# A graph network on one core: the third layer's transposes moved to DMA, its scans laid out by feature

## The chip, the cores and the metric

The kernel runs on one core of one Trainium2 chip. The metric is device time in microseconds (us), from the launch of the program to its end. The engines of the core work from queues of their own and meet through semaphores: TensorE (PE) multiplies, VectorE (DVE), ScalarE (ACT) and GpSimd (POOL) work on tiles in SBUF, SyncE (SP) issues DMA transfers. [...]

## The reference, cut to what matters

A stack of four graph layers over 12500 nodes and 200000 edges, sorted by destination. The change lies in the third, a tensor product layer:

```python
def _forward(x, edge_src, edge_dst, edge_vec, emb, norm, W1, W2):
    xs = concatenate([x[edge_src, :8], x[edge_dst, :8]], axis=1)
    xv = concatenate([x[edge_src, 8:].reshape(E, 8, 3), x[edge_dst, 8:].reshape(E, 8, 3)], axis=1)
    y1, y2 = _sph(edge_vec)
    h = 2.0 ** 0.5 * relu(emb @ W1 / 10.0 ** 0.5)
    w = (h @ W2 / 16.0 ** 0.5).reshape(E, 7, MUL, MOUT)
    ...
    s_act = TANH_GAIN * tanh(s_out)
    gates = TANH_GAIN * tanh(g_out)
    edge_ftr = concatenate([s_act, (gates[:, :, None] * v_out).reshape(E, 24)], axis=1) * norm[:, None]
    return segment_sum(edge_ftr, edge_dst, num_segments=N)
```

Each edge needs its source's and its destination's row of 32 values, 16 hidden values from its 10 attributes, 48 outputs that are sums of products of hidden values with linear forms of the row, and a sum of all edges with one destination.

## The kernel before

Edges are laid out with 1568 (J) consecutive ones on each of 128 partitions, and the third layer runs over them in 28 chunks (NCH) of 56 columns (JC). A chunk has 14 steps (NG) of 4 columns (G). Buffers of chunks alternate.

The row of an edge in `zin` has 96 values: destination, projections, source, destination, ten attributes, padding. How it is filled: GpSimd gathers the source rows of the next chunk, one indirect DMA for each column, 5 (TAKES) in each of the first 12 steps (L482). SP loads the destination rows, which are there only where a destination begins, into `dst_rows`, and VectorE spreads them with scans over 56 elements, one for each of 32 features, along the columns (L1183, steps 0 to 3; the mark of a begin is in `pen`). VectorE projects on the edge's direction in step 11 (L1472 to L1480).

Then each float is split into three bfloat16 parts, 8 columns (V) at a time: high by ScalarE (L605, `ea<-zin`), the rest by GpSimd (L577), the middle by ScalarE (`ea<-rest`), the low by GpSimd (L584). High and rest are done in one step, middle and low in the next. TensorE transposes the parts of a step's 4 columns, 12 blocks of 128 x 128 (L923), into two banks of PSUM, and ScalarE copies them to `tz` (two copies, L605). TensorE multiplies one step behind: for each column 4 matmuls of 400 columns (L944) and 2 of 384 (L949). Three places of two banks hold the products of the columns; columns 0 and 2 share one. ScalarE takes the relu of the 16 hidden values (L754).

The 768 products of a column with the hidden values, a tile, are made by VectorE for columns 0, 1 and 2 (L1486, `product`) and by ScalarE for column 3, in 16 activations with a scale (L744). VectorE sums over 16, two columns at a time (L1496, `sum_pair`), into `att` or `fetched`. For the chunk before it multiplies with gates and directions (steps 4 to 6, `combine2`, L1447 to L1458), after a tanh by ScalarE in step 2 (L760), and scans the sums of segments, 32 scans over 56 (steps 7 and 8, L1158, marks in `keep`). SP stores the rows.

The order on each engine is that of its `step2`, by hand: VectorE does product 0, the second sum of the step before, products 1 and 2, the first sum, and then what the step has beside. Every engine waits in order.

## Time and profile before

| | us |
|---|---|
| median of 3 runs | 11578.35 |
| lowest, highest | 11568.02, 11596.62 |
| the profiled execution | 11589.63 |
| its span | 11587.8 |

The profile is one execution. Its engines' busy times are unions of instructions; an instruction may begin before the one ahead of it has ended, so that the distance from start to start is a little shorter than the duration. The third layer's loop lies between about 4508 and 7838 us of the span. Rows in the timeline merge neighbouring instructions of one line (x2 is two of them), and brackets show how long the engine was idle before and who released it.

### The profile page before, as it was taken

What the parts mean: (1) busy time and instruction counts of PE and PEld (TensorE: products, weight loads), DVE (VectorE), ACT (ScalarE), POOL (GpSimd) and SP (SyncE); (2) the same over time, 40 slices, a digit from 0 to 9 for tenths busy, and PEclk for the clock granted to TensorE, in tenths of its full rate; (3) what the DMA queues carried; (4) which work ended last, traced back from release to release, by engine and by line L of the source; (5) the groups of instructions that cost most, each with busy time, mean ns of one, the idle gap of its engine ahead of it and who ended that gap; (6) DMA issues with size and microseconds to landing.
All of it is one profiled execution on the core that took longest, in us unless ns stands there. A gap on an engine that the chain in (4) does not pass through costs nothing.

```text
span 11587.8 us, 134976 instructions
## 1 busy us (share of the span) xinstructions
PE 7813.8 (67%) x40912; PEld 4336.1 (37%) x40912; DVE 7190.8 (62%) x12427; ACT 3470.4 (30%) x11176; POOL 8259.0 (71%) x8210
## 2 busy tenths in 40 slices
PE   2289999528888812666666666663877775877772
PEld 2245555314444401333333333331444442444441
DVE  9622332236666643999999999994555552655553
ACT  0034433200000003777777777770000001000000
POOL 6777777577777767767767676746777775777776
PEclk9966666569999956999999999996988885988886
DMA  3135444211111111111111111101111111111111
GB/s 126 16 51 69 62 61 61 36 21 32 31 31 32 34 36 23 24 31 24 30 25 29 26 24 31 24 19 29 30 30 30 30 30 27 30 30 30 30 30 27
DMA packets 909217, 402.55 MB, mean 35 GB/s; under 512 B 752361, under 2 KB 879606, under 8 KB 908525
## 3 DMA queue, kind: packets, MB, share of 16 engines
q1 hardware_dynamic: 658730, 269.24, 10.7%
q0 software_dynamic: 250048, 128.35, 7.8%
q8 instruction: 168, 2.75, 0.1%
q14 instruction: 271, 2.22, 0.1%
HBM read 227.06 MB, written 169.99 MB: 34 GB/s over the span
## 4 chain that ended last, share of the span: by engine, by line
POOL 51%; issue 22%; DVE 15%; PE 5%; ACT 5%; DMA 1%; DVEq 1%; ACTq 0%; POOLq 0%; SPq 0%
POOL zin L482 32%; POOL ea L482 6%; ACT prod L744 4%; POOL fetched L482 4%; DVE prod L1486 3%; DVE att L1496 3%; DVE fetched L1496 3%; PE psum L944 3%; POOL spread L487 3%; POOL dst_rows L482 2%; POOL att L482 2%; POOL qtemp L482 2%; DVE zout L1158 2%; DVE zin L1183 1%; PE psum L949 1%
## 5 line engine op out<-in xcount | busy, mean ns | idle before, releaser
L482 POOL DMA_INDIRECT zin<-table,idx x5432 | 5311.0, 978 | 1695.8 <-issue 1580.6
L887 PE MATMUL psum<-zin,dst_rows 128*128 128x448 bf16 (+1 forms) x17640 | 3715.2, 368 | 1016.9 <-DVE dst_rows L1278 1013.7
L887 PEld LDWEIGHTS psum<-zin,dst_rows 128*128 128x128 bf16 x17640 | 1743.4, 100 | 2728.1 <-DVE dst_rows L1278 1073.1
L944 PE MATMUL psum<-wz,tz 128*128 128x400 bf16 x6272 | 1484.1, 364 | 1131.6 <-DVE prod L1486 1126.9
L638 ACT ACTIVATE dst_rows<-ident,rest 128x128 f32<-128x128 f32 x843 | 337.9, 401 | 4179.4 <-PE psum L878 4179.4
L744 ACT ACTIVATE prod<-psum,hid 128x48 f32<-128x48 f32 x6272 | 1262.2, 391 | 100.8 <-PE psum L949 81.2
L944 PEld LDWEIGHTS psum<-wz,tz 128*128 128x128 bf16 x6272 | 597.6, 104 | 1750.0 <-DVE prod L1486 1262.6
L1486 DVE TENSOR_TENSOR prod<-psum,hid 128x768 f32<-128x768 f32 x1176 | 1082.5, 948 | 224.1 <-ACT hid L754 188.5
L1289 DVE TENSOR_TENSOR hid<-psum,dst_rows 128x448 f32<-128x448 f32 (+1 forms) x840 | 526.3, 627 | 982.7 <-PE psum L887 982.7
L605 ACT ACTIVATE tz<-psum 128x512 bf16<-128x512 bf16 (+4 forms) x1205 | 857.3, 759 | 755.7 <-PE psum L853 411.8
L1278 DVE TENSOR_TENSOR dst_rows<-psum,part_row 128x896 bf16<-128x896 f32 x843 | 909.2, 1078 | 16.7 <-DVE carry L1324 10.0
L482 POOL DMA_INDIRECT ea<-table,src_idx x728 | 688.9, 946 | 221.9 <-issue 221.9
L1317 DVE TENSOR_TENSOR_SCAN zout<-psum,carry,zin 128x56 f32<-128x56 f32 (+1 forms) x1792 | 425.4, 312 | 659.4 <-DMA zin<-table,idx 659.4
L949 PE MATMUL psum<-wz,tz 128*128 128x384 bf16 x3136 | 833.6, 350 | 0.0
L1293 DVE TENSOR_REDUCE zin<-hid 128x32 f32<-128x448 f32 (+1 forms) x840 | 792.9, 944 | 28.8
L867 PEld LDWEIGHTS psum<-w,hid 64*128 64x128 f32 x3136 | 577.1, 274 | 474.2 <-issue 463.7
L1496 DVE TENSOR_REDUCE fetched<-prod 128x96 f32<-128x1536 f32 x392 | 683.0, 1742 | 0.6 <-ACT prod L744 0.6
L1496 DVE TENSOR_REDUCE att<-prod 128x96 f32<-128x1536 f32 x392 | 683.0, 1742 | 0.0
L860 PE MATMUL psum<-tz,w 96*64 96x512 f32 x784 | 644.5, 918 | 0.3 <-ACT tz L605 0.3
L867 PE MATMUL psum<-w,hid 64*128 64x32 f32 x3136 | 622.8, 354 | 0.0
L482 POOL DMA_INDIRECT fetched<-rows,end_idx x500 | 502.2, 1004 | 157.8 <-issue 150.8
L577 POOL TENSOR_TENSOR rest<-zin,ea 128x768 f32<-128x768 f32 x196 | 323.9, 1652 | 368.0 <-ACT ea L605 365.7
(268 smaller groups left out, 7762.3 us busy)
## 6 DMA issues: line engine op xcount, KB each, us to landing
rows<-zout SPq DMA_DIRECT2D x112, 896.0 KB, 3.9
zin<-table,idx POOLq DMA_INDIRECT x5432
rows<-zout SPq DMA_DIRECT2D x28, 952.0 KB, 3.9
spread<-ea SPq DMA_DIRECT2D x33, 784.0 KB
zin<-in_a SPq DMA_DIRECT2D x28, 896.0 KB, 10.7
zin<-spread SPq DMA_DIRECT2D x28, 896.0 KB, 16.8
dst_rows<-spread SPq DMA_DIRECT2D x28, 896.0 KB
ea<-table,src_idx POOLq DMA_INDIRECT x728
```

The lines of the kernel that those rows point to most:

```text
L482: return pool.indirect_dma_start(out=dst, out_offset=None, in_=src, in_offset=bass.IndirectOffsetOnAxis(ap=index, axis=0))
L605: return act.activation(dst, src, ACT.Copy)
L744: ins = act.activation(by_hidden[0][:, :, :, k], by_hidden[1][:, :, :, k], ACT.Copy, scale=hid[:, 0, 48 + k:49 + k])
L860: pe.matmul(bank[2 + g % 2][0:64, :], w01[:, :], tz[0:ZW, g % 2, 0:512], start=True, stop=True).then_inc(sem("hidden0"), 1)
L867: ins = pe.matmul(bank[4 + g % 2][:, j * F:(j + 1) * F], hid[0:64, g % 2, j * P:(j + 1) * P], w02[:, :], start=True, stop=True)
L887: ins = pe.matmul(picked_p[odd][:, 0:n], hot_rows[odd][:, way, :], thirds(k)[third][:, way, :], start=(way == 0 and third == 0), stop=(way ...
L944: ins = pe.matmul(y[:, place[j], 1, 0:NB], rows_[1 + r], wz[q][:, NA + r * NB:NA + (r + 1) * NB], start=(r == 0 and q == 0), stop=(r == 1 ...
L949: ins = pe.matmul(y[:, place[j], 0, 0:NA], rows_[0], wz[q][:, 0:NA], start=(q == 0), stop=(q == 1))
L1278: tt(hot_rows[odd], shown_p[odd].unsqueeze(1).broadcast_to([P, WAYS, P]), part_row[:, :].unsqueeze(2).broadcast_to([P, WAYS, P]), ALU.is_equal
L1293: dve.tensor_reduce(zrow(b, table_w[k])[:, POOLED + r, 0:w], line.rearrange("p v w -> p w v"), AX.X, ALU.add).then_inc(sem(f"chosen_row{k} ...
L1486: tt(prod[:, j].rearrange("p (a o k) -> p a o k", a=2, k=16), y[:, place[j], :, 0:NA].rearrange("p a (o k) -> p a o k", k=16), hid[:, 0, 1 ...
L1496: dve.tensor_reduce(eo[b][:, G * g + 2 * q:G * g + 2 * q + 2, :].rearrange("p j w -> p (j w)"), prod[:, 2 * q:2 * q + 2].rearrange("p j (o ...
```

## The change

In the third layer alone:

- The parts are transposed by DMA: SP issues one for each step, from SBUF to SBUF, 128 partitions of 1536 bfloat16, straight into `tz`. TensorE's 12 transposes and ScalarE's two copies are gone. All 8 banks hold column products, a place for each of the 4 columns. TensorE is no longer a step behind the transposes. Splits come a step earlier.
- ScalarE makes tile 3 in every step and tile 2 in odd ones; VectorE makes 0, 1 and, in even steps, 2. The relus come in pairs. Tiles 2 and 3 are double buffered.
- Scans run over 448 elements, 8 features of 56 columns behind one another, with marks repeated 8 times and 0 at the first column of each; the carry is put into the first column by a small operation beforehand. There are 4 for the destination rows and 4 for the segments in each chunk. ScalarE turns `dst_rows` to that layout (steps 0 and 1), places the result in `zin` (steps 5 and 6), and turns the output rows (step 12). The marks are stored to memory once, and SP loads them repeated for each chunk.
- GpSimd gathers 4 rows in each of 14 steps and is 4 steps ahead; 16 more gathers stand before the loop. The projection comes in step 10, tanh in 3, combining in 5 to 7, segment scans in 8 and 9. `src_idx`, whose space is used, is loaded again after the layer.

```diff
-TAKES = 5
+TAKES = 4
+AHEAD = 4
...
-        y = psum[:, 2 * 512:8 * 512].rearrange("p (j a w) -> p j a w", j=3, a=2)
-        place = (0, 1, 0, 2)
+        y = psum[:, :].rearrange("p (j a w) -> p j a w", j=4, a=2)
...
+            def turn(i, b, c, s):
+
+                n = c * NG + s
+                if s % 2 == 0:
+                    hold(sp, sem("split2"), c * NV + s // 2 + 1)
+                if not (isinstance(n, int) and n < 2):
+                    hold(sp, sem("column2"), G * (n - 1))
+                blocks = 3 * G * (s % 2)
+                sp.dma_start_transpose(
+                    tz_b[:, s % 2].rearrange("p j s e -> p (j s) e"),
+                    parts[:, (b + s // 2) % 2, blocks:blocks + 3 * G].rearrange("p j k f -> p (j k f)")
+                    ).then_inc(sem(f"transposed2_{s % 2}"), 16)
+                if s == 13:
+                    if not (isinstance(c, int) and c == 0):
+                        store_turned(1 - b, c - 1)
+                    load_eight(1, c)
+                if isinstance(c, int) and c >= NCH - 2:
+                    return
+                if s == 2:
+                    load_idx(2, b, c + 2)
+                if s == 12:
+                    load_a10(b, c + 2)
+                    load_dst_rows(c + 2)
+                    hold(sp, sem("dst_spread2"), c + 2)
+                    load_eight(0, c + 2)
...
             take_rows(0, 0, 0, 0, JC)
             split_rest(0, 0, 0)
             split_low(0, 0, 0)
+            split_rest(0, 0, 1)
+            take_rows(0, 1, 1, 0, TAKES * AHEAD)
...
+                n = c * NG + s
+                for pair in range(2):
+                    relu2(n, s, pair)
+                act.wait_ge(sem("relu2"), 2 * n + 2)
+                after(act, sem("summed2"), 2 * n - 2)
+                if s % 2:
+                    scale_tile(s, 2)
+                scale_tile(s, 3)
+                if nxt := next_split(b, c, s):
+                    (split_high if s % 2 else split_mid)(*nxt)
+                if not (isinstance(c, int) and c == NCH - 1):
+                    if s < 2:
+                        turn_dst(c + 1, s)
+                    if s in (5, 6):
+                        place_dst(1 - b, c + 1, s - 5)
+                if not (isinstance(c, int) and c == 0):
+                    if s == 3:
+                        tanh2(1 - b, c - 1)
+                    if s == 12:
+                        turn_rows(i, b, c - 1)
...
+                pe.wait_ge(sem(f"transposed2_{s % 2}"), 16 * (NG // 2 * c + s // 2 + 1))
+                for j in range(G):
                     if j == 3:
-                        after(pe, sem("act_product2"), m)
+                        after(pe, sem("act_product2"), n)
+                    elif j == 2 and s % 2 == 0:
+                        after(pe, sem("act_wide2"), NG // 2 * c + s // 2)
                     else:
-                        after(pe, sem("product2"), 3 * m + (0, -1, 1)[j])
+                        after(pe, sem("product2"), done - (3 if s % 2 else 2) + j + 1)
...
+            def spread2(c, part):
+
+                if part == 0:
+                    if isinstance(c, int) and c == 0:
+                        dve.wait_ge(sem("first"), 16 * 3)
+                    dve.wait_ge(sem("dst_turned2"), 2 * (c + 1))
+                    for half in range(2):
+                        t = by_feature[half][:, :, 0]
+                        ins = stt(t, carry_in[:, 16 * half:16 * half + 16], column(c), t, ALU.mult, ALU.max)
+                    ins.then_inc(sem("dst_begun2"), 1)
+                    dve.wait_ge(sem("dst_begun2"), c + 1)
+                    dve.wait_ge(sem("eight_loaded0"), 16 * (c + 1))
+                for q in range(2):
+                    t = by_feature[part][:, 8 * q:8 * q + 8].rearrange("p f j -> p (f j)")
+                    ins = scan(t, eight[0], t, 0.0, ALU.mult, ALU.max)
+                ins.then_inc(sem("dst_scanned2"), 1)
...
+                    product(n, g, 1)
+                    if g % 2 == 0:
+                        product(n, g, 2)
+                    sum_pair(cc, bb, g, 0)
...
-                if not last and s < 4:
-                    spread_part(2, ni, nb, c + 1, zrow(nb, ZW), pen, s)
-                if s == 11 and not last:
+                if not last and s in (2, 3):
+                    spread2(c + 1, s - 2)
+                if s == 10 and not last:
```

## Rows read from the trace of the kernel before

**Rows 1.** The page, first part: busy time, share of the span and instructions.
```profile
PE 7813.8 (67%) x40912; PEld 4336.1 (37%) x40912; DVE 7190.8 (62%) x12427; ACT 3470.4 (30%) x11176; POOL 8259.0 (71%) x8210
```
**Rows 2.** Window view, steady loop: length, busy of PE, PEld, DVE, ACT, POOL, clock, DMA.
```profile
5085.00:7458.30 2373.30, 1554.23 (x10084) 872.31 (x10082) 2226.17 (x3022) 1755.70 (x6460) 1650.13 (x1400) 0.92 0.14 27
```
**Rows 3.** Chain that ended last, in time (start, us, what): 21 such marks.
```profile
5085.00 2.02 DVE qtemp L1472 x2
...
7458.30 2.02 DVE qtemp L1472 x2
```
**Rows 4.** Waits, 5085.00 to 7457.60: in total, times, longest.
```profile
DVE prod L1486 <- ACT hid L754: 131.8, 89, 2.6
```
**Rows 5.** Timeline of VectorE, three steps (start, us, line, operation, idle before).
```profile
6166.16 0.96 DVE L1486 TENSOR_TENSOR prod<-psum,hid 128x768 f32<-128x768 f32 x1 [2.32 <-ACT hid L754]
...
6173.64 0.96 DVE L1486 TENSOR_TENSOR prod<-psum,hid 128x768 f32<-128x768 f32 x1 [1.47 <-ACT hid L754]
...
6181.38 0.94 DVE L1486 TENSOR_TENSOR prod<-psum,hid 128x768 f32<-128x768 f32 x1
6182.23 1.75 DVE L1496 TENSOR_REDUCE fetched<-prod 128x96 f32<-128x1536 f32 x1
6183.89 1.82 DVE L1486 TENSOR_TENSOR prod<-psum,hid 128x768 f32<-128x768 f32 x2
...
6187.27 1.92 DVE L1183 TENSOR_TENSOR_SCAN zin<-pen,carry_in,dst_rows 128x56 f32<-128x56 f32 x8
```
**Rows 6.** Lines by form over two chunks, 6035.74 to 6272.12: busy, mean ns, idle before.
```profile
L1183 DVE TENSOR_TENSOR_SCAN zin<-pen,carry_in,dst_rows 128x56 f32<-128x56 f32 x64 | 17.0, 337 | 0.0
L1158 DVE TENSOR_TENSOR_SCAN zout<-keep,carry,zout 128x56 f32<-128x56 f32 x64 | 15.0, 311 | 0.0
```
**Rows 7.** Lines by form, whole span, VectorE: the longest scan.
```profile
L1331 DVE TENSOR_TENSOR_SCAN ea<-pen,fix,ea 128x1568 f32<-128x1568 bf16 x1 | 3.5, 3484 | 103.7 <-DMA ea<-spread 103.7
```
**Rows 8.** Timeline of VectorE: the projection's first operation, and the product behind it.
```profile
6152.58 1.08 DVE L1472 TENSOR_TENSOR zin<-zin,ea 128x896 f32<-128x896 f32 x1
...
6157.84 0.95 DVE L1486 TENSOR_TENSOR prod<-psum,hid 128x768 f32<-128x768 f32 x1
```
**Rows 9.** Timeline of ScalarE: turned copies, high split, tile, tanh, middle split.
```profile
6188.64 1.51 ACT L605 ACTIVATE tz<-psum 128x1024 bf16<-128x1024 bf16 x2 [0.67 <-PE psum L923]
...
6191.07 1.48 ACT L605 ACTIVATE ea<-zin 128x1536 bf16<-128x1536 f32 x1
...
6192.80 3.22 ACT L744 ACTIVATE prod<-psum,hid 128x48 f32<-128x48 f32 x16 [0.17 <-ACT hid L754]
6195.75 1.06 ACT L760 ACTIVATE fetched<-fetched 128x896 f32<-128x896 f32 x1
...
6199.02 0.84 ACT L605 ACTIVATE ea<-rest 128x768 bf16<-128x768 f32 x1
```
**Rows 10.** Timeline of all engines: a column behind the product that ended at 6174.60.
```profile
6174.65 0.85 PE L944 MATMUL psum<-wz,tz 128*128 128x400 bf16 x4 [0.85 <-DVE prod L1486]
...
6175.34 0.49 PE L949 MATMUL psum<-wz,tz 128*128 128x384 bf16 x2
```
**Rows 11.** Timeline of GpSimd: a gather and the low split behind it.
```profile
6184.17 0.94 POOL L482 DMA_INDIRECT zin<-table,idx  x1 [0.30 <-issue]
6185.13 1.65 POOL L584 TENSOR_TENSOR ea<-rest,ea 128x768 bf16<-128x768 f32 x1
```
**Rows 12.** DMA view: issues, KB each, median us from issue to landing.
```profile
rows<-zout SPq DMA_DIRECT2D x112, 896.0 KB, 3.9
...
zin<-spread SPq DMA_DIRECT2D x28, 896.0 KB, 16.8
...
zin<-in_a SPq DMA_DIRECT2D x28, 280.0 KB, 6.4
...
table<-prod SPq DMA_DIRECT2D x3, 384.0 KB, 2.3
```
**Rows 13.** Window view, ten us with the last segment scans of a chunk.
```profile
6240.00:6250.00 10.00, 7.66 (x36) 3.94 (x36) 10.00 (x25) 5.59 (x23) 7.77 (x6) 0.66 0.08 11
```

More of the change, by code:

```diff
@@ L448, in body2, with store_turned @@
                              ).then_inc(sem(f"loaded2_{b}"), 16)
-                if not isinstance(i, int):
-                    store_rows(2, i - 1, b, c - 2)
-            chunks(sp, body2)
-            store_rows(2, HALF - 1, 0, NCH - 2)
-            store_rows(2, HALF - 1, 1, NCH - 1)
+            for b in range(2):
+                load_idx(2, b, b)
+                load_a10(b, b)
+            sp.wait_ge(sem("spread"), 16 * NT * 3)
+            load_dst_rows(0)
+            sp.wait_ge(sem("keep_stored"), 16)
+            load_eight(0, 0)
+            load_dst_rows(1)
+            sp.wait_ge(sem("dst_spread2"), 1)
+            load_eight(0, 1)
+            def turn(i, b, c, s):
[22 more added lines that the diff above has]
+                    load_eight(0, c + 2)
+            def store_turned(b, c):
+                hold(sp, sem("rows_turned2"), c + 1)
+                sp.dma_start(rows[2][0:EP].rearrange("(p j) w -> p (j w)", j=J)[:, wcols(c, F)], orow_flat(1, F)
+                             ).then_inc(sem(f"stored{b}"), 16)
+            steps(sp, turn, 0)
+            store_turned(1, NCH - 1)
+            sp.dma_start(src_idx[:, :], d["src"]).then_inc(sem("src_idx_loaded"), 16)
             for k in (3, 4):
@@ L704, in split_high @@
                     act.wait_ge(sem("ready2"), c + 1)
-                after(act, sem("transposed2"), 2 * (c * NV + v) - 2)
+                for parity in range(2):
+                    after(act, sem(f"transposed2_{parity}"), 16 * (c * NV + v - 1))
                 z = zrow(b, ZW)[:, v * V:(v + 1) * V, :].rearrange("p j (s f) -> p (j s) f", s=3)
@@ new lines, in turn_rows, with scale_tile @@
+            def turn_rows(stores, b, c):
+                act.wait_ge(sem("scanned"), 2 * NCH + c + 1)
+                if not (isinstance(c, int) and c == 0):
+                    act.wait_ge(sem(f"stored{b}"), 16 * (HALF * 2 + stores))
+                copy(orow(1, F), out_features.rearrange("p f j -> p j f")).then_inc(sem("rows_turned2"), 1)
+            def scale_tile(g, j):
+                to, of = [t.rearrange("p a (o k) -> p a o k", k=16) for t in
+                          (prod[:, product_place(g, j)].rearrange("p (a o) -> p a o", a=2), y[:, j, :, 0:NA])]
+                for k in range(16):
+                    ins = act.activation(to[:, :, :, k], of[:, :, :, k], ACT.Copy,
+                                         scale=hid[:, 0, 64 * (g % 2) + 16 * j + k:64 * (g % 2) + 16 * j + k + 1])
+                ins.then_inc(sem("act_wide2" if j == 2 else "act_product2"), 1)
@@ L760, in tanh2 @@
                 act.activation(eo[b][:, :, 0:16], eo[b][:, :, 0:16], ACT.Tanh).then_inc(sem("tanh2"), 1)
+            for half in range(2):
+                turn_dst(0, half)
+            for half in range(2):
+                place_dst(0, 0, half)
             split_high(0, 0, 0)
             split_mid(0, 0, 0)
-            steps(act, step2, 1)
+            split_high(0, 0, 1)
+            steps(act, step2, 0)
             tanh2(1, NCH - 1)
+            turn_rows(HALF, 0, NCH - 1)
             copy_mask(2)
@@ L1415, in _ @@
             link(tt(ea[:, 2], vec[:, :, 2], ea[:, 5], ALU.mult))
+            for m in range(2):
+                link(dve.memset(eight_rows[m][:, :, 0:1], 0.0))
             link(dve.memset(zrow(0, ZW)[:, :, ZE:ZW], 0.0))
@@ new lines, in segments2 @@
+            def segments2(c, part):
+                if part == 0:
+                    dve.wait_ge(sem("combined2"), c + 1)
+                    t = out_features[:, :, 0]
+                    stt(t, carry[:, 0:F], column(c), t, ALU.mult, ALU.add).then_inc(sem("out_begun2"), 1)
+                    dve.wait_ge(sem("out_begun2"), c + 1)
+                    dve.wait_ge(sem("eight_loaded1"), 16 * (c + 1))
+                for q in range(2 * part, 2 * part + 2):
+                    t = out_flat[:, 8 * q * JC:8 * (q + 1) * JC]
+                    ins = scan(t, eight[1], t, 0.0, ALU.mult, ALU.add)
+                if part == 1:
+                    ins.then_inc(sem("scan_steps"), 1)
+                    dve.wait_ge(sem("scan_steps"), 2 * NCH + c + 1)
+                    dve.tensor_copy(carry[:, 0:F], out_features[:, :, JC - 1]).then_inc(sem("scanned"), 1)
+                    dve.wait_ge(sem("scanned"), 2 * NCH + c + 1)
@@ L1534, in _ @@
             for part in range(2):
[L1535 removed]
+                segments2(NCH - 1, part)
             carry_over(2, krow, ALU.mult, ALU.add, 0.0)
```

238 lines of the change are left out of this document (112 added, 126 removed).

## The prediction

> **What bounds the kernel now.** I read the page's first part, then the window view of the third layer, the chunk marks in the chain, the waits of that stretch, and last the timelines of single steps. The page [rows 1] shows no engine near full over the span, so the question is what limits the changed stage. In the steady loop [rows 2] VectorE is busy 2226.2 of 2373.3 us, 94%; every other engine has slack. The chain passes the same projection 21 times between the marks of [rows 3], so a chunk of 56 edge columns takes (7458.30 - 5085.00) / 20 = 118.7 us, of which VectorE is busy 111.3 and idle 7.4. Its idle time is waiting for ScalarE's relu [rows 4].
>
> A chunk has 14 steps. In [rows 5] a step is product, sum, product, product, sum: from 6181.38 to the scans at 6187.27 is 5.89 us (products start 0.87 apart, a sum lasts 1.74). 14 of them are 82.5 us, which leaves 28.8 us a chunk of other VectorE work ("extras"). Where a step has an extra, VectorE sets its length; where it has none, a step takes 7.5 us (6166.16 to 6173.64) and VectorE waits.
>
> **What the change takes from VectorE.**
> - One product in two steps goes to ScalarE: a product is 0.87 us from start to start [rows 5], so 7 x 0.87 = 6.1 us a chunk.
> - Scans. 64 spread scans cost 17.0 and 64 segment scans 15.0 us in two chunks [rows 6], 16.0 us a chunk. A scan of 56 takes 311 ns [rows 6] and one of 1568 takes 3484 ns [rows 7]: 2.1 ns an element, with 0.2 us for the rest. A scan of 448 is then 1.13 us, 1.06 from start to start by the same overlap; eight are 8.5. Three small starts of carries and their waits add about 1.1. Gain 6.4.
> - Combining loses its last copy of 448 elements, some 0.4 us by the sizes around it, but writes with a stride of 56 elements. The nearest rows for a strided write are the scans themselves, 0.27 us into rows of 96 and 0.23 into rows of 32 [rows 6]; I take no net gain, with bounds -0.3 and +1 us.
> VectorE's own work falls from 111.3 to about 99 us a chunk.
>
> **What it gives ScalarE.** The copies of the turned blocks go: 1.5 us a step [rows 9], 21 a chunk. Seven more tiles of 16 activations come, 2.95 us each (6192.80 to 6195.75): 20.7. The four relus of a step become two. Turning and placing are copies of 896, 448 and 1792 elements; the nearest row is tanh over 896 elements, 1.06 us, so together some 6.2 us. TensorE loses 12 transposes a step.
>
> **Which cycle limits it then.** Totals don't decide, since the engines hand tiles to each other. Take an even step with its relu at time 0. Relus and the wait on them (0.6), tile (2.95) and middle split (0.84 and a gap) are 4.5 us. VectorE's first product starts at 0.3. Its third product ends 4.35 later; only then may column 2 of the odd step be computed, and column 3 behind it. A column takes 1.18 us from the product's end and 1.0 us from the one before [rows 10]. So ScalarE's second relu of the odd step can't come before 0.3 + 6.8 = 7.1 us. Then follow 0.37 us, two tiles (5.90) and the high split (1.39): the next even relu is at 14.76. A pair of steps without extras takes 14.8 us; VectorE's 10.9 us fit in it. Now the extras, pair by pair (steps 0-1, 2-3, ...):
> - 0-1: turning two halves, the second at the end of the odd step (+1.0), and the first new scans wait for it and last 2.8: 18.3.
> - 2-3: tanh in the odd step, 15.8; 4-5: placing, 16.0.
> - 6-7: VectorE's combining and two scans, 16.3.
> - 8-9: two scans, then the projection, 5.26 us (6152.58 to the product at 6157.84 [rows 8]): 18.8.
> - 10-11 and 12-13: 14.8 each; the 1.8 us turn of the output lies in an even step, where ScalarE has slack.
> Sum 114.6 us. The same reckoning for the old order gives about 7.1 us for the step that lasted 7.5; the new order has four such steps, part of the miss lay where the clock was low, and I add 1 us: 115.6 against 118.7, 3.1 a chunk, 87 us over 28 chunks.
>
> **The edges.** Ahead of the loop GpSimd now issues 16 more gathers before the second low split; at 1.25 us each (0.94 and an issue gap of 0.30 [rows 11]) that is 20 us, of which the first pair of steps covers about 8: +12 us once. Reloading the source indices (784 KB) happens under the 100 fetches at the layer's end, a cover of over 100 us at 1.25 us each. Storing the mask bits is one small DMA; I cost both at 0, and at most 4 us each without cover [rows 12].
>
> **The DMA transposes.** No row shows one. Bounds from 384 KB transfers up: a plain store of 384 KB landed after 2.3 us, 896 KB after 3.9 us, 280 KB in short runs after 6.4, and 896 KB in short runs after 16.8 [rows 12]. How late may it land? SP waits for the low split. GpSimd does the rest split after ScalarE's high one (done at 1.8 us in the pair), four gathers (5.1 us), then the low split (1.65): the transpose is issued at about 8.7. It must land 2.3 us, two columns and a relu, before the next even relu at 14.76. So 3.8 us are free, and beyond that a pair lasts 10.9 us plus the landing time. Behind SP's wait are queued the second transpose, the output store, and the loads of masks, rows and attributes; those have a chunk of lead. I take 2.3 to 3.9 us (nearest in size and a plain queue), so no cost.
>
> On this the Trainium skill speaks twice. Its page Advanced Engine Details and Errata (X-Bar Transpose) says transposes run as fast as regular DMAs; by that the sum stands. Its page VectorE: DVE Perf Modes (The three transpose paths) lists 1309 ns for one 128 x 128 block through the crossbar; if blocks don't overlap, twelve are an estimated 15.7 us. No row of before shows which holds; the last rival below is the mechanism, priced from rows.
>
> **Sum.** 11589.6 (profiled execution) - 87 + 12 = 11515. That execution is 11 us above the median of the runs, so 11505 against 11578.35.
>
> **Rivals.**
> - A, transposes land a little late: the case on the other side. At 6.4 us (the row of 280 KB in short runs) five pairs take 10.9 + 6.4 = 17.3 instead of 14.8 to 16.3, and 0-1 and 8-9 stay: 123.6 us a chunk, 4.9 x 28 + 12 more: 11740. It decides from a landing time of about 5 us, where the pairs reach 15.9 and the gain is used up. For it: some gathers last longer than that of [rows 11] and push the low split later. Against: later stores of the same queue land in 3.9. Chance 0.24.
> - B, one slow stream: at 16.8 us a transpose, two in flight in one queue, 14 x (16.8 - 2) = 207 us a chunk: +88 x 28, about 14050. Chance 0.07.
> - C, the lock between the engines is looser than I reckon and VectorE's work binds: 99 + the old idle 7.4 is 106 to 109 us a chunk, -10 x 28 + 12: 11310. For it: TensorE's gaps become short. Its clock fell to a mean of 0.66 in the ten us of the last long scans [rows 13], and such extras shrink. Chance 0.14.
> - D, nothing visible: the lock costs 2 us more than I reckon, from strided writes and gathers, 117.7 to 119 us: 11560 to 11600. Chance 0.12. Its form "doesn't do what it says" would be the new scans at several ns an element.
> - Forecast: 0.43.
>
> **Chances and range.** About 0.3% (35 us) is what can be told from no change. Forecast: 0.38 faster, 0.05 same. C is faster; D same; A and B slower. Faster 0.53, same 0.16, slower 0.31. The range leaves out B and the ends of A and C: 11320 to 11770; the forecast's own is 11440 to 11560.
>
> **What would show it.** Right: chunk marks 115 to 116 us apart; VectorE idle 13 to 17 us a chunk, more than before, behind ScalarE's relu, in pairs of steps; ScalarE waiting for TensorE 1 to 2 us at the second relu of odd steps; scans of 448 at 1.13 us; first new scans after ScalarE's turning; transposes landing under 3.8 us. Wrong: TensorE waiting for the DMA transposes in every pair (A, B), or VectorE idle under 9 us (C).

## The result, and the profile after

The changed kernel takes 11917.0 us (median of 4 runs, 11897.7 to 11927.0) against 11587.5 (4 runs, 11568.0 to 11608.0): a ratio of 1.028, with a 95% interval of 1.026 to 1.031. It is slower by some 330 us, where I had forecast 11505 us and a gain. The forecast is 412 us too low, and the time lies above the range, which ended at 11770.

The page's first part, and the window over 23 chunks of the steady loop (columns as in [rows 2]). PSUM, named in all that follows, is the memory that TensorE's matmuls write and from which ScalarE and VectorE take the columns.
```profile
PE 7786.1 (65%) x36208; PEld 4118.4 (35%) x36208; DVE 7022.8 (59%) x10749; ACT 3712.0 (31%) x12912; POOL 8250.7 (69%) x8210
...
5008.58:8000.55 2991.97, 1783.91 (x7730) 837.06 (x7729) 2428.90 (x2094) 2214.74 (x8856) 1877.02 (x1611) 0.81 0.37 68
```
A chunk is 2991.97 / 23 = 130.1 us, where it was 118.7 [rows 3]: 11.4 more in each of 28 chunks are 319 us, nearly all of the difference. VectorE's work did shrink, from 111.3 to 105.6 us a chunk, but it is now idle for 24.5. TensorE's granted clock fell from 0.92 to 0.81. The waits of that window (in total, times, longest):
```profile
ACT hid L854 <- PE psum L1033: 742.2, 406, 5.2
PE psum L1029 <- DMA tz<-ea: 718.9, 156, 9.4
POOL rest L643 <- ACT ea L678: 636.3, 162, 8.0
DVE prod L1606 <- ACT hid L854: 438.4, 136, 7.3
```
TensorE waits 31 us a chunk for the DMA transposes, once in nearly every pair of steps; ScalarE waits 32 us for TensorE; and VectorE's wait of [rows 4] has grown from 6.6 to 19.1 us a chunk. One pair (steps 4 and 5), from the timeline of all engines (start, us, engine, line, operation, idle before):
```profile
6260.88 0.53 ACT L854 ACTIVATE hid<-psum 128x32 f32<-128x32 f32 x2
6261.36 0.96 DVE L1606 TENSOR_TENSOR prod<-psum,hid 128x768 f32<-128x768 f32 x1 [3.28 <-ACT hid L854]
...
6264.48 0.96 ACT L678 ACTIVATE ea<-rest 128x768 bf16<-128x768 f32 x1
...
6264.90 1.51 PE L1029 MATMUL psum<-wz,tz 128*128 128x400 bf16 x4 [1.35 <-DVE prod L1606]
...
6267.10 1.64 POOL L650 TENSOR_TENSOR ea<-rest,ea 128x768 bf16<-128x768 f32 x1
6267.28 1.96 DVE L1566 TENSOR_TENSOR att<-att,ea 128x448 f32<-128x448 f32 x1
...
6269.00 3.79 SPq L494 DMA_TRANSPOSE tz<-ea  x2
...
6269.53 0.20 ACT L854 ACTIVATE hid<-psum 128x32 f32<-128x32 f32 x1 [2.25 <-PE psum L1033]
6269.84 6.29 ACT L847 ACTIVATE prod<-psum,hid 128x48 f32<-128x48 f32 x32
6269.97 1.68 DVE L1569 TENSOR_TENSOR qtemp<-att,ea 128x448 f32<-128x448 f32 x3
...
6273.67 0.85 PE L1029 MATMUL psum<-wz,tz 128*128 128x400 bf16 x4 [4.18 <-DMA tz<-ea]
...
6275.10 1.51 PE L1029 MATMUL psum<-wz,tz 128*128 128x400 bf16 x4 [0.18 <-DVE prod L1606]
...
6275.73 1.73 ACT L678 ACTIVATE ea<-zin 128x1536 bf16<-128x1536 f32 x1
...
6276.40 0.84 PE L1033 MATMUL psum<-wz,tz 128*128 128x384 bf16 x2
...
6277.05 1.34 PE L1029 MATMUL psum<-wz,tz 128*128 128x400 bf16 x4
6277.10 2.22 ACT L678 ACTIVATE zin<-src_idx 128x448 f32<-128x448 f32 x2
...
6278.97 0.44 ACT L854 ACTIVATE hid<-psum 128x32 f32<-128x32 f32 x1
...
6279.44 0.96 DVE L1606 TENSOR_TENSOR prod<-psum,hid 128x768 f32<-128x768 f32 x1 [1.15 <-ACT hid L854]
```
The low split starts 5.7 us after the first product, SP issues the transpose at 6269.00, and TensorE starts on it 4.67 us later. Behind that wait the second column's four matmuls last 1.51 us instead of 0.85, and the third column starts 1.95 us after it where 1.0 was usual: its matmuls stream 4 x 400 + 2 x 384 = 2368 columns, which in 1.95 us are 1.2 a nanosecond, the lower level of the clock (1.2 of 2.4 GHz). The clock had been there once before in this pair, at 6264.90, behind waits for VectorE's products and ahead of its wait for a transpose.

The pair is 18.1 us long; I had given it 16.0. What makes it long is read from ScalarE. From the first relu (6260.88) to the second relu of the odd step (6269.53) it is 8.65 us, where I had 7.1: that relu came behind columns at the lower clock. From there on ScalarE doesn't stand still: two tiles, the high split, then the placing of two times 448 elements, and behind it at 6278.97 the next relu. The columns for this relu were done at 6277.24 (6276.40 + 0.84), so the transpose of this pair, late as it was, did not lengthen it.

So a wait of TensorE isn't yet a loss. Between 6181.77 and 6312.48, one chunk, TensorE waits seven times for a transpose (27.3 us together), but ScalarE stands idle before the relu next behind it in only two of the seven (from the timelines of SyncE, TensorE and ScalarE, each wait with the relu behind it):
```profile
6213.43 0.36 SPq L515 DMA_DIRECT2D rows<-zout  x1
...
6220.73 1.51 PE L1029 MATMUL psum<-wz,tz 128*128 128x400 bf16 x4 [8.55 <-DMA tz<-ea]
...
6224.26 0.20 ACT L854 ACTIVATE hid<-psum 128x32 f32<-128x32 f32 x1 [3.19 <-PE psum L1033]
...
6291.29 1.51 PE L1029 MATMUL psum<-wz,tz 128*128 128x400 bf16 x4 [5.13 <-DMA tz<-ea]
...
6295.37 0.20 ACT L854 ACTIVATE hid<-psum 128x32 f32<-128x32 f32 x1 [1.24 <-PE psum L1033]
```
Ahead of the longer of the two SP had waited for ScalarE's copy of the output rows, to store them; the transpose was issued behind that store at 6214.72, though its low split had ended at 6212.96, and took 6.01 us.

Lines by form over one chunk, ScalarE, then VectorE's new scans (busy, mean ns):
```profile
L678 ACT ACTIVATE zout<-zout 128x1792 f32<-128x1792 f32 x1 | 3.6, 3648 | 0.0
L678 ACT ACTIVATE zin<-src_idx 128x448 f32<-128x448 f32 x2 | 2.2, 1290 | 0.0
L678 ACT ACTIVATE hid<-dst_rows 128x896 f32<-128x896 f32 x1 | 2.0, 2007 | 0.0
L678 ACT ACTIVATE zin<-hid 128x896 f32<-128x896 f32 x1 | 2.0, 2005 | 0.0
L678 ACT ACTIVATE src_idx<-dst_rows 128x896 f32<-128x896 f32 x1 | 1.9, 1858 | 0.0
...
L1533 DVE TENSOR_TENSOR_SCAN src_idx<-src_idx 128x448 f32<-128x448 bf16 x2 | 2.1, 1078 | 0.1
...
L1552 DVE TENSOR_TENSOR_SCAN zout<-src_idx,zout 128x448 f32<-128x448 bf16 x4 | 5.6, 1433 | 0.1
```
The copies that turn and place cost 11.7 us a chunk where I had reckoned 6.2. A scan of the destination rows takes 1.08 us (worked out: 1.13), a segment scan 1.43 on the mean.

### The profile page after: what moved, and what is told of

The parts are those of the page before. It is cut to its first block, busy times and chain, and to the rows that moved or that the text cites. A ratio compares the mean times of both kernels' runs of the same rounds, so it can differ in the third digit from the quotient of the medians.

```text
span 11924.3 us, 124123 instructions
## 1 busy us (share of the span) xinstructions
PE 7786.1 (65%) x36208; PEld 4118.4 (35%) x36208; DVE 7022.8 (59%) x10749; ACT 3712.0 (31%) x12912; POOL 8250.7 (69%) x8210
## 4 chain that ended last, share of the span: by engine, by line
POOL 52%; issue 19%; ACT 11%; PE 8%; DVE 6%; DMA 4%; SPq 0%; DVEq 0%; ACTq 0%; POOLq 0%
POOL zin L548 32%; ACT prod L847 7%; POOL ea L548 6%; PE psum L1029 4%; POOL fetched L548 4%; DMA tz<-ea 3%; POOL spread L553 2%; POOL dst_rows L548 2%; POOL att L548 2%; POOL qtemp L548 2%; PE psum L1033 2%; ACT ea L678 1%; DVE prod L1606 1%; DVE att L1623 1%; DVE fetched L1623 1%
## 5 line engine op out<-in xcount | busy, mean ns | idle before, releaser
L548 POOL DMA_INDIRECT zin<-table,idx x5432 | 5258.0, 968 | 1706.8 <-issue 1557.7
L1029 PE MATMUL psum<-wz,tz 128*128 128x400 bf16 x6272 | 1691.4, 404 | 1824.4 <-DMA tz<-ea 1235.7
L847 ACT ACTIVATE prod<-psum,hid 128x48 f32<-128x48 f32 x9408 | 1863.6, 435 | 39.1
L1029 PEld LDWEIGHTS psum<-wz,tz 128*128 128x128 bf16 x6272 | 660.8, 114 | 2637.7 <-issue 1295.0
L1606 DVE TENSOR_TENSOR prod<-psum,hid 128x768 f32<-128x768 f32 x980 | 913.1, 948 | 583.6 <-ACT hid L854 571.1
L1033 PE MATMUL psum<-wz,tz 128*128 128x384 bf16 x3136 | 918.4, 380 | 0.0
L643 POOL TENSOR_TENSOR rest<-zin,ea 128x768 f32<-128x768 f32 x196 | 358.5, 1829 | 799.2 <-ACT ea L678 799.1
L1260 DVE TENSOR_TENSOR_SCAN zin<-psum,carry_in,zin 128x56 f32<-128x56 f32 (+1 forms) x896 | 204.7, 309 | 614.2 <-DMA zin<-spread 614.2
```

Of the source, the lines that this page charges most:

```text
L548: return pool.indirect_dma_start(out=dst, out_offset=None, in_=src, in_offset=bass.IndirectOffsetOnAxis(ap=index, axis=0))
L847: ins = act.activation(to[:, :, :, k], of[:, :, :, k], ACT.Copy, scale=hid[:, 0, 64 * (g % 2) + 16 * j + k:64 * (g % 2) + 16 * j + k + 1])
L1029: pe.matmul(y[:, j, 1, 0:NB], rows_[1 + r], wz[q][:, NA + r * NB:NA + (r + 1) * NB], start=(r == 0 and q == 0), stop=(r == 1 and q == 1))
L1033: ins = pe.matmul(y[:, j, 0, 0:NA], rows_[0], wz[q][:, 0:NA], start=(q == 0), stop=(q == 1))
L1606: tt(prod[:, product_place(g, j)].rearrange("p (a o k) -> p a o k", a=2, k=16), y[:, j, :, 0:NA].rearrange("p a (o k) -> p a o k", k=16), ...
```

## Experiments

Times are medians, ratios to the kernel before with 95% intervals. Each run stands beside measurements of its own of the kernel before (medians of 11580 to 11592 us). In the expectations "the lock" is the round of waits in which ScalarE's relus, the tiles, VectorE's products and TensorE's columns release one another.

**The two halves of the change apart.** s_alone is the kernel before with the new scans and ScalarE's turning and placing; t_alone is the changed kernel with the old scans, and so has the DMA transposes and the new order of tiles alone.

> The scans of 448 elements with ScalarE's turning and placing, on the kernel before: transposes stay on TensorE, ScalarE keeps one tile a step. Theory (the loss sits in the DMA transposes): VectorE saves 5 to 6 us a chunk in steps that it sets, ScalarE's copies give most of it back, 11500 to 11620 us. Rival (ScalarE's strided copies are the loss): 130 us a chunk like the changed kernel's, near 11850.

> The changed kernel with the old scans of 56 elements by VectorE and none of ScalarE's turning and placing; transposes by DMA, tiles shared as in the change. Theory: most of the loss of 330 us is here, 11780 to 11950. Rival (the copies are the loss): 11600 or less.

s_alone took 11870.7 us (1.025, 1.023 to 1.027), t_alone 11887.9 (1.026, 1.024 to 1.028). Each half loses nearly as much as both together (330), so the losses overlap. My theory of t_alone held; that of s_alone (the scans gain, and the transposes are the loss) fell to its rival.

s_fix mends an order on SP that I had put into s_alone myself:
```diff
-load dst_rows(c); load_eight(0, c); load_idx(c); load a10(c); store_turned(c - 2); load_eight(1, c - 1)
+load_idx(c); load a10(c); load dst_rows(c + 1); load_eight(0, c + 1); store_turned(c - 2); load_eight(1, c - 1)
```


> s_alone (scans of 448 with ScalarE's turning and placing, on the kernel before) with SP's order mended: it loads the next chunk's indices and attributes ahead of its wait for the turned output rows. In s_alone GpSimd waited 5.6 us a chunk for indices, which was the order that I had given SP and no part of the change. Theory: s_alone's loss of 283 us is 60 to 150 us of that wait and the rest the copies on ScalarE's path, total 11720 to 11810. Rival 1 (only the wait was the loss): below 11600. Rival 2 (the wait was covered): 11850 to 11880.

11823.2 us (1.020, 1.019 to 1.022): 48 us were my order's, 236 remain. The new scans with their copies lose alone, with TensorE's transposes and its clock of 0.82 over the span nearly as before (0.83). The trace of s_fix shows by which way:
```profile
6266.35 3.61 ACT L648 ACTIVATE zout<-zout 128x1792 f32<-128x1792 f32 x1
6269.74 0.36 ACT L832 ACTIVATE hid<-psum 128x16 f32<-128x16 f32 x2
...
6270.13 0.96 DVE L1617 TENSOR_TENSOR prod<-psum,hid 128x768 f32<-128x768 f32 x1 [5.96 <-ACT hid L832]
```
ScalarE's copy stands ahead of the next step's relus, these follow it without a gap, and VectorE has waited 5.96 us for them. The same happens behind both turning copies and the first placing (2.67, 3.81 and 2.09 us at 6160.01, 6169.82 and 6206.06).

**The landing of the transposes.** a_low issues them earlier by two gathers; a_quarter moves 3 of 12 blocks in each (the rest of its columns are computed from stale rows); a_none moves none after the first two steps.
```diff
-take_rows(4 of 4 gathers); split_low
+take_rows(2 of 4 gathers); split_low; take_rows(the other 2)     (a_low, even steps)
...
-sp.dma_start_transpose(tz_b[:, s % 2], 3 * G blocks)
+sp.dma_start_transpose(tz_b[:, s % 2, 0], 3 blocks)              (a_quarter)
+sp.sem_inc(sem(f"transposed2_{s % 2}"), 16)                      (a_none)
```


> The changed kernel with GpSimd's low split after 2 instead of 4 gathers in even steps, so that the even transposes are issued up to 2.5 us earlier. Theory (transposes land too late): 2 us less in five pairs a chunk, 10 x 28 = 280 us less, about 11650. Rival (ScalarE's own work sets the pair): within 40 us of the changed kernel, 11880 to 11920.

> The changed kernel with each DMA transpose cut to 3 of its 12 blocks, so that three columns in four are computed from stale blocks; all waits stay. Theory: the landing time of some 4.7 us has a part that grows with the blocks, 1.5 to 2 us, which five pairs a chunk give back: 11680 to 11780. Rival (a fixed latency, or the transfers don't matter): no change, 11880 to 11920.

> The changed kernel in which only the first two transposes are done; in place of every later one SP only raises the semaphore that TensorE waits for, after the same two waits. What it leaves out: the columns are computed from the rows of the first two steps, so the output of the layer is wrong. A landing time of nearly zero and no DMA traffic of the transposes. Theory: TensorE's wait of 30 us a chunk shrinks to what the low split itself is late (under 8), the pairs go to 15 to 18 us, a chunk to 116 to 121 us, total 11530 to 11680; less a landing of 0 instead of 4.7 in seven pairs, 33 us a chunk at most. Rival (the low split and its coupling to the middle split hold the pair, not the landing): under 5 us a chunk gained, total above 11780.

a_low 11941.4 us (1.031), a_quarter 11829.4 (1.021), a_none 11771.2 (1.016, 1.014 to 1.017). All three theories expected more (near 11650, 11680 to 11780, 11530 to 11680). A quarter of the bytes gives back 88 us, no transfer at all 146. Even with rows that "land" at once the kernel loses 184 us: the landing is the smaller part of the loss. In a_quarter a transpose did land sooner (2.70 us at 6436.50, where the changed kernel's of the same step took 3.90 at 6232.57), but most waits for it cost nothing. In a_low the low split had only got in line behind ScalarE's middle split, for which GpSimd now waited 2.2 to 3.7 us.

**Splits a step earlier.** This takes the landing off the path whole, with the same transfers: e_split the changed kernel, te_split with the old scans. e_store also moves a store.
```diff
-v = (s + 3) // 2
+v = (s + 4) // 2
-(split_high if s % 2 else split_mid)(*nxt)
+(split_mid if s % 2 else split_high)(*nxt)     (and on GpSimd rest and low likewise)
...
-if s == 13: store_turned(1 - b, c - 1); load_eight(1, c)
+if s == 2: store_turned(b, c - 2); load_eight(1, c - 1)     (e_store)
```


> The changed kernel with all four splits of a pair of steps moved one step earlier: the high and rest splits of pair v+1 in the even step of pair v-1, the middle and low splits in its odd step. The transposes then find their parts ready a whole pair ahead, and SP waits only for the columns of two steps before. Theory (the loss is the chain low split, issue, landing of 4 to 6 us, and the clock that falls in TensorE's wait): the wait of TensorE for the transposes goes from about 30 us a chunk to under 5, pairs go from 17 to 20 us to 15 to 18, a chunk from 130.1 to 117 to 121 us, total 11560 to 11680. Rival 1 (landing is not the limit, the lock between relu, tiles and products is longer than reckoned even at full clock): the wait changes its name and the total stays at 11850 to 11950. Rival 2 (transposes slow one another or the gathers when issued early): landings of over 6 us, no gain.

> The changed kernel with the old scans and without ScalarE's turning and placing (as t_alone), and all splits one step earlier (as e_split). Theory: t_alone took 129.7 us a chunk, of which the late transposes are all of the loss over the reckoned pair of 14.8 us; with VectorE's own work of about 105 us and its idle time of 7 to 10 a chunk is 112 to 116 us, total 11400 to 11520, which would beat the kernel before. Rival (the pairs don't get shorter than a step of 8 us whatever is ready): 120 us a chunk, total 11650 or more.

> e_split with one thing more: SP issues the store of the turned output rows and the load of mask bits behind it two steps into the next chunk instead of at step 13. In the trace of e_split SP stood at that store until ScalarE's turning was done (6194.6), three transposes were queued behind it and TensorE waited 10.4 us for them, once a chunk. Theory: this wait took back what the earlier splits gave; the chunk gets 5 to 9 us shorter than e_split's 130, total 11650 to 11770, still above te_split's 11657, since ScalarE's copies of 10.4 us a chunk lie on its path. Rival (the wait is covered by other work of the lock): total 11850 to 11900.

te_split took 11657.5 us (1.007, 1.005 to 1.008), 230 less than t_alone, but above the 11400 to 11520 of my theory: its rival held. e_split took 11902.6, no gain, and its timeline shows why:
```profile
6194.86 0.36 SPq L515 DMA_DIRECT2D rows<-zout  x1
...
6196.15 5.38 SPq L494 DMA_TRANSPOSE tz<-ea  x2
...
6202.06 1.51 PE L1031 MATMUL psum<-wz,tz 128*128 128x400 bf16 x4 [10.43 <-DMA tz<-ea]
```
SP stood at the store of turned rows until ScalarE's 3.6 us copy had ended, with the transposes queued behind it; TensorE waited 10.43 us once a chunk. e_store moves that store and takes 11802.2 (1.016, 1.013 to 1.020). Early splits and the free queue are worth 115 us together; my range for it ended at 11770. Between 6000 and 8000 TensorE of e_store never waits for a transpose, and 215 us of the loss are still there.

**TensorE's column time.** a_warm adds 24 small matmuls a step to raise the clock. e_half and b_half do three matmuls a column instead of six (the low parts of the weights are left out), e_half on e_store, b_half on the kernel before.
```diff
+for k in range(24): pe.matmul(y[:, 0, 1, NB:512], ident_b, ident_b[:, 0:512 - NB])     (a_warm)
 pe.wait_ge(sem(f"transposed2_{s % 2}"), ...)
...
-for q in range(2): pe.matmul(y[:, j, 1, 0:NB], rows_[1 + r], wz[q][...])
+for q in range(1): pe.matmul(y[:, j, 1, 0:NB], rows_[1 + r], wz[q][...])     (e_half, b_half)
```


> The changed kernel in which TensorE, behind its wait for the first product and ahead of its wait for the transposed rows, does 24 more matmuls of 128 columns in every step (2 to 3 us at full clock, into a part of the accumulator that the columns write anew). Nothing that others wait for is added while the transposes are still on their way. Theory: the granted clock rises from 0.80 to above 0.9, the four columns after a wait take 1.0 instead of 2.0 us each, and about 1 to 2 us of each pair come back: a chunk 5 to 10 us shorter, total 11650 to 11800. Rival (the clock falls with the waits but nothing on the cycle hangs on it, or the added matmuls are late themselves in steps that did not wait): total 11880 or more.

> e_store in which TensorE multiplies with the high parts of the weights alone, three matmuls a column instead of six. What it leaves out: the low parts of the weights, so the output is less exact. A column then takes some 0.5 us at full and 1.0 us at half clock instead of 1.0 and 2.0. Theory (ScalarE's 28.8 us of waiting for TensorE a chunk come partly from columns at half clock, which are on the way from a product to the next relu): 5 to 9 us a chunk, total 11550 to 11660. Rival (the wait comes from VectorE's products, which free the accumulators, and columns fit in it): within 60 us of 11802.

> The kernel before with the high parts of the weights alone, three matmuls a column instead of six. What it leaves out: the low parts of the weights. Theory (its columns run at full clock and VectorE works through, so only the 7 us of idle time a chunk can come back): 30 to 120 us, total 11470 to 11560. Rival (TensorE's column time is on the path as much as in the changed kernel): 11380 to 11400.

a_warm brought the clock to 0.85 between 6000 and 8000 and no time (11924.8). It doesn't settle the clock's price, since the added matmuls stand in front of columns too. e_half took 11596.7 us, 205 less than e_store, though its granted clock between 6000 and 8000 was 0.56, against 0.81. ScalarE's wait for TensorE, e_store and then e_half, between 6000 and 8000:
```profile
ACT hid L857 <- PE psum L1037: 453.5, 194, 4.1
```
```profile
ACT hid L857 <- PE psum L1037: 294.7, 211, 3.1
```
b_half took 11534.5, 52 less than the kernel before. So column time weighs four times as much in e_store as in the kernel before. That relus now come right behind columns and VectorE no longer covers them is my reading of the two waits; no run takes the columns' time and the sharing of tiles apart.

**ScalarE's copies.** e_few is e_store with these copies cut to 8 of 56 columns, so most turned rows are left out.
```diff
-copy(by_feature[half], dst_rows as "p f j")
+copy(by_feature[half][:, :, 0:8], dst_rows as "p f j", [..., 0:8])     (and the four others)
```


> e_store with ScalarE's turning and placing copies cut to 8 of 56 columns in all chunks but the first (7 copies a chunk stay, each a seventh as long). What it leaves out: most columns of the turned rows, so its output is wrong. Theory (each microsecond of these copies lies on the lock, 10.4 us a chunk of which about 9 go): 6 to 9 us a chunk less than e_store's 126.3, total 11540 to 11640, at or below te_split's 11657. Rival (the new scans or their place are the loss, not the copies): within 60 us of e_store's 11802.

11695.3 us (1.009, 1.007 to 1.011), 107 less than e_store: 3.8 us a chunk where I expected 6 to 9. The copies are on the path, but not with their whole length. Some 38 us of te_split's lead over e_store (145 us) are left; that they are the longer scans and the waits for the turning wasn't tested.

**The order of the extras.** te_bal and te_bal2 are te_split with VectorE's extras spread over the pairs; e_bal2 does it for the changed kernel, with ScalarE's copies in even steps; b_bal and b_bal5 for the kernel before.
```diff
-segment scans in steps (8, 9), projection whole in step 10
+segment scans in quarters in steps (8, 11, 12, 13)                               (te_bal)
+and the projection's multiplications in step 9, its sums in 10; AHEAD = 5        (te_bal2)
-turn_dst(c + 1) in 0, 1; projection whole in 10; AHEAD = 4; tanh in 3; place_dst in 5, 6; spread2 in 2, 3; combine2 in 5 to 7; segments2 in 8, 9
+turn_dst(c + 2) in 8, 10; projection in 9 and 10; AHEAD = 5; tanh in 2; place_dst in 4, 6; spread2 in 1, 2; combine2 in 3, 5, 6; segments2 in 8, 11 (e_bal2)
-segment scans in steps (7, 8), projection in 11, TAKES = 5
+segment scans in quarters in (8, 9, 12, 13); store one chunk later               (b_bal5)
+and the projection in 10 and 11; TAKES = 6                                       (b_bal)
```


> te_split (old scans, early splits) with VectorE's extra work spread more evenly over the pairs: the segment scans in four parts in steps 8, 11, 12 and 13 instead of two in 8 and 9, and the store of their rows in step 2 of the next chunk. In te_split a pair without extras took 14.6 to 15.1 us, and pairs with 9 us of extras took 19 to 20. Theory (each pair has some 4 us of VectorE's time free inside the lock, so extras cost nothing where they fit): a chunk of 119.4 goes to 112 to 116, total 11450 to 11570, below the kernel before. Rival (VectorE's work is on the path in every pair and only its sum counts): total within 30 us of te_split's 11657.

> te_bal with the projection's three multiplications a step earlier than its sums, for which GpSimd gathers five steps ahead instead of four. Theory: the longest extra left, 5.3 us at one place, is halved, 1 to 2 us a chunk: 30 to 60 us below te_bal. Rival (both halves lie in the same pair of steps): within 20 us of te_bal.

> e_store with the extras spread over the pairs: turning of the rows for the chunk after next in steps 8 and 10, placing in 4 and 6, tanh in 2, all in even steps, where ScalarE has one tile and waits for TensorE; VectorE's spread scans in steps 1 and 2, combining in 3, 5 and 6, segment scans in 8 and 11, the projection in 9 and 10 with GpSimd one step further ahead. Theory (pairs take 14.8 us, even steps leave ScalarE about 1.5 us and VectorE 3.9 us a pair): a chunk of 126.3 goes to 112 to 117, total 11420 to 11560, below the kernel before and below te_bal2's 11570. Rival (ScalarE's copies lie on the path wherever they stand): total 11680 or more.

> The kernel before with nothing of the change, its extras spread evenly: the segment scans in four parts in steps 8, 9, 12 and 13 instead of two in 7 and 8, the projection's multiplications in step 10 and its sums in 11 instead of all in 11, gathers 6 a step instead of 5, the stores of output rows one chunk later. In the trace of before VectorE waits 7 us a chunk in the steps without extras ([rows 4, 5]), which last 7.5 us, and works through in those with them. Theory (5.9 us of products and sums and 2.1 of extras in every step leave VectorE always busy): a chunk of 118.7 goes to 112 to 115, total 11400 to 11500, faster than both kernels and than the changed kernel with the same treatment (11570). Rival (the waits come back elsewhere, for the lock leaves VectorE 1.5 us a step in any case): total 11560 or more.

> b_bal with five gathers a step and the whole projection in step 11, as in the kernel before: only the segment scans lie in four parts in steps 8, 9, 12 and 13, and the stores one chunk later. Theory (GpSimd's splits, moved by the sixth gather, fell on the spread scans, and that collision of some 1.3 us each was the loss): the spread scans are back at 1.9 to 2.2 us, a chunk takes 115 to 119 us, total 11480 to 11600. Rival (moving the extras shifts the steps themselves against the splits, whatever the gathers): spread scans or segment scans above 3 us again, total 11650 or more.

te_bal 11633.8 us (1.004), te_bal2 11569.9 (0.999, 0.998 to 1.000), e_bal2 11574.8 (1.000, 0.998 to 1.001), b_bal 11733.8 (1.013, 1.011 to 1.015), b_bal5 11543.0 (0.997, 0.996 to 0.998). te_bal fell to its rival, te_bal2 lies 64 us below it, where I had said 30 to 60, e_bal2 lies between theory and rival, and b_bal5's theory held. Three things follow. With nothing but another order (of steps, gathers and loads) e_bal2 is 227 us faster than e_store and 342 than the changed kernel: all that the change computes was had at the time of the kernel before, and in no order that I tried at a better one. TensorE's clock was 0.81 between 6000 and 8000 in e_bal2 as in e_store, so this gain isn't the clock's. Of the versions that compute everything b_bal5, which has nothing of the change, is the fastest, by a little. And b_bal, on which I was wrong, shows a cost that I had not in my sum. Its timeline twice, VectorE and GpSimd side by side:
```profile
6151.62 1.80 DVE L1203 TENSOR_TENSOR_SCAN zin<-pen,carry_in,dst_rows 128x56 f32<-128x56 f32 x1
6151.63 1.66 POOL L591 TENSOR_TENSOR ea<-rest,ea 128x768 bf16<-128x768 f32 x1
...
6266.90 1.66 POOL L584 TENSOR_TENSOR rest<-zin,ea 128x768 f32<-128x768 f32 x1
6266.91 1.79 DVE L1203 TENSOR_TENSOR_SCAN zin<-pen,carry_in,dst_rows 128x56 f32<-128x56 f32 x1
```
A scan of 56 columns that begins beside a split lasts 1.8 us in place of 0.3. Lines of VectorE between 6000 and 8000, b_bal, then b_bal5:
```profile
L1203 DVE TENSOR_TENSOR_SCAN zin<-pen,carry_in,dst_rows 128x56 f32<-128x56 f32 (+1 forms) x480 | 182.4, 449 | 0.0
```
```profile
L1203 DVE TENSOR_TENSOR_SCAN zin<-pen,carry_in,dst_rows 128x56 f32<-128x56 f32 (+1 forms) x448 | 110.7, 318 | 0.0
```
With 32 spread scans a chunk that is 4.2 us, or 117 of the 191 us between the two. b_bal5 takes back the sixth gather and the projection's new place together. The lengthened scans lie in steps 0 to 3, where the two differ in the gathers alone: the sixth gather had moved the splits onto them. What made up the other 74 us wasn't looked into.

## Why the prediction was wrong

The prediction walked one round through all engines with every term at its price in the kernel before. The terms that failed are the column at full clock, ScalarE's copies at half their price, VectorE's extras priced as if alone, and the transposes at no cost. No single one makes up the loss.

- **Who limits the kernel before** (VectorE at 94%, waiting for relus in the steps without extras): nothing in the runs speaks against it. b_half, which shortens the columns behind which those relus come, gained 52 us.
- **VectorE's work, "falls from 111.3 to about 99".** It fell to 105.6. The step that failed is that I priced each extra as if nothing ran beside it. From the timelines, VectorE's segment scans with a split and without, and its projection with a split:
```profile
6294.31 1.64 POOL L643 TENSOR_TENSOR rest<-zin,ea 128x768 f32<-128x768 f32 x1 [2.18 <-ACT ea L678]
6294.36 3.52 DVE L1552 TENSOR_TENSOR_SCAN zout<-src_idx,zout 128x448 f32<-128x448 bf16 x2
...
6303.69 2.06 DVE L1552 TENSOR_TENSOR_SCAN zout<-src_idx,zout 128x448 f32<-128x448 bf16 x2
...
6312.39 3.52 DVE L1593 TENSOR_TENSOR qtemp<-zin,ea 128x896 f32<-128x896 f32 x2
6312.63 2.34 POOL L643 TENSOR_TENSOR rest<-zin,ea 128x768 f32<-128x768 f32 x1 [3.62 <-ACT ea L678]
```
Two segment scans that begin with a split take 3.52 us, two without one 2.06. Two of the projection's multiplications take 3.52, where one takes 1.08 alone [rows 8]. The combining's first multiplication in the pair above lasts 1.96 us beside a split (6267.10), where three of its size at 6269.97 take 1.68 together. These three meetings add some 4.2 us to a chunk. The strided write of the combining, for which I took no net cost with a bound of 1 us, adds to it: 448 elements take 0.97 to 0.98 us into the new layout and 0.62 in place (L1567, L1566).
- **ScalarE's copies, "together some 6.2 us".** 11.7. The row I took, tanh over 896 elements in 1.06 us, reads and writes in order. A copy that turns features and columns takes 1.86 to 2.01 for as many, and 3.65 for 1792: 2.1 ns an element, twice the price. In e_store cutting most of them gave back 107 us (e_few), and in s_fix VectorE waited for relus behind them. That the output's turn costs nothing in an even step was wrong as well: SP's store waited for it with transposes queued behind. The longest waits of TensorE stand there, 8.55 us in the changed kernel (low split and landing included) and 10.43 in e_split.
- **The transposes, "I take 2.3 to 3.9 us ... so no cost".** Issued about when I said (7.6 us after the first product, where I had 8.4), they let TensorE start after 4.67 us, or 3.90 at best with nothing ahead in the queue (6232.57 to 6236.47), past the 3.8 that I had reckoned to be free, and after 6.01 behind the store of turned rows (6214.72 to 6220.73). By the prediction's own rule 4.67 is 0.9 us of a pair without extras; in the pair shown it was nothing, as ScalarE's copies ended later. Rival A had this mechanism, and its limit of "about 5 us" was too generous, because it knew no other loss in the same pair. Its price of 11740, which still holds the 11 us that the forecast takes off for the profiled execution, came out 177 us low. The landing by itself cost 146 us (a_none); early splits, which take it off the path with the low split ahead of it, gave 115 with the store moved (e_store) and 230 with the old scans (te_split). So the sign that I had named, TensorE waiting for a transpose in every pair, came true (156 waits in 161 pairs) and told less than I took it to tell. The Trainium skill's page Advanced Engine Details and Errata (X-Bar Transpose) says transposes are as fast as regular DMAs. A store of the same 384 KB, from SBUF to memory, landed in 2.3 us [rows 12] and the transposes in 3.9 at best, so in this trace they are not. The Trainium skill's page VectorE: DVE Perf Modes (The three transpose paths) gives 1309 ns for a block, which would make an estimated 15.7 us of twelve, one after another. At 4.67 us for twelve the trace doesn't agree: they overlap, or one takes less.
- **The cycle, "a pair of steps without extras takes 14.8 us".** This is the step that failed in the pair shown. Where the parts are early and ScalarE has no copies, te_split has such pairs of 14.6 to 15.1 us, so the number held there. In part that is luck, for its 6.8 us is the sum of 4.35, 1.18 and 1.0, which are 6.5. But I put a column at 1.0 us from a row at full clock [rows 10]. Where TensorE had waited before, for a product or a transpose, columns came up to 1.95 us apart, and column time is on this cycle (e_half, 205 us). In rival C I had even written that TensorE's gaps would become short. The change took away the transposes that had filled those gaps: with them on TensorE the clock was 0.87 between 5500 and 7500 (s_fix), without them 0.79 (t_alone).
- **The extras, pair by pair.** The sum for them is where the order matters, and I had taken the order as given. Spreading them is worth 227 us once the splits are early (e_store to e_bal2). Its seven pairs add up to 114.8, not 114.6, some 6 us over 28 chunks.
- **Not settled.** What the clock alone costs in the changed kernel: no run here kept it high without adding work in front of the columns. These parts also overlap (278 and 296 us apart, 330 together), so the single gains don't add up to 412.

## What to carry to other kernels

Moving work off the busiest engine pays only if the loop through the other engines doesn't get longer: walk one round of it with each new hand-over at its latency (a transfer's whole landing, the waits ahead of it in its queue), look beside each operation for what runs on the other engines, and price a copy by a row with the same stride. Before a wait is called a loss, see whether the engine that comes next was idle for it. Taking filler work off TensorE can lower its clock just where a column's time has come onto the path; here it fell from 0.92 to 0.81. Before adding to a tuned loop, try the order alone: an even spreading of VectorE's extras and early splits made up here for all that the change had cost (e_bal2), and the kernel before got a little out of the same thing (b_bal5).

## Unexpected about the hardware

- A VectorE operation with two inputs in SBUF that starts as a GpSimd split starts takes 1.3 to 1.5 us longer (1.80 instead of 0.3 us for a scan of 56; a group of eight 3.4 instead of 1.9, [rows 5]), about the split's own 1.65 us. Products, which have one input in PSUM, last 944 to 950 ns on the mean in all the runs. The Trainium skill's page SBUF — State Buffer (SBUF: two separate sides) names it: VectorE and GpSimd share a pair of ports as an exclusive lock, which a VectorE operation takes if both its inputs lie in SBUF and GpSimd's operation reads SBUF. The traces agree: the scan of 1.80 us ended 0.13 us behind the split.
- The DMA transposes of twelve blocks took 3.9 to 4.7 us from issue to use with no other transfer just ahead in SP's queue, and 6.01 behind a store and a load of marks. With three blocks they took 2.70 (6436.50 to 6439.20) and, behind the same store and load, 4.50 (6293.40 to 6297.90 in a_quarter): a quarter of the blocks saves 1.2 to 1.5 us, and the larger part of the time stays.
